# The last feed-forward part of a two-layer transformer kernel, taken token tile by token tile

**Trace summary.** The page is one execution under the profiler, slowest core; times in us unless marked ns, Lnnn a source line. Parts: engine busy times, 40 slices in busy tenths (PEclk is TensorE's granted clock), DMA queues, the critical chain, the costliest instruction groups (busy, mean ns, idle before and its releaser), DMA issues.

```text
span 148.3 us, 3830 instructions; the slowest of 8 cores (147.2 to 148.3 us)
## 1 busy us (share of the span) xinstructions
PE 135.7 (91%) x1160; PEld 96.0 (65%) x1163; DVE 93.5 (63%) x207; ACT 93.8 (63%) x184; POOL 41.1 (28%) x54
## 2 busy tenths in 40 slices
PE   4988999999999998888889799999999979999992
PEld 1346677876777765366647468766677735499792
DVE  5505889999998574785768978168873133213752
ACT  1725376898667689947579967995788920123810
POOL 7360000004057920002600005999950100000000
PEclk9999999999999999999999999999999999999999
DMA  3858999980000000000000000000000000000002
GB/s 74 214 155 192 336 272 329 339 223 24 0 4 0 0 4 0 2 7 0 2 0 0 0 4 0 0 7 0 4 2 0 4 0 0 4 0 0 0 4 71
DMA packets 3442, 8.45 MB, mean 57 GB/s; under 512 B 768, under 2 KB 1408, under 8 KB 2912
## 3 DMA queue, kind: packets, MB, share of 16 engines
q1 hardware_dynamic: 2848, 7.62, 17.5%
q10 hardware_dynamic: 576, 0.59, 1.5%
HBM read 7.95 MB, written 0.26 MB: 55 GB/s over the span
## 4 chain that ended last, share of the span: by engine, by line
PE 76%; issue 6%; DVE 6%; DMA 4%; ACT 4%; POOL 1%; ACTq 0%; DVEq 0%; POOLq 0%
PE PS L1185 12%; PE PS L1222 12%; PE PS L1242 10%; DMA wk_s<-wk 4%; PE PS L1649 4%; PE PS L1071 4%; PE PS L1083 4%; PE PS L1120 3%; PE PS L1196 3%; PE PS L1166 3%; PE PS L1680 3%; PE PS L1106 2%; PE PS L1256 2%; PE PS L1302 2%; DVE mneg L753 2%
## 5 line engine op out<-in xcount | busy, mean ns | idle before, releaser
L753 DVE TENSOR_REDUCE mneg<-PS 128x1 f32<-128x512 f32 x64 | 41.9, 687 | 9.3 <-PE PS L1185 7.8
L452 ACT ACTIVATE prob<-PS 128x512 f32<-128x512 f32 x64 | 35.3, 598 | 10.2 <-PE PS L1222 8.8
L1185 PE MATMUL PS<-KS,QS 128*128 128x512 f32 x64 | 26.3, 444 | 1.3 <-DVE mneg L753 0.6
L1222 PE MATMUL PS<-QS,KS 128*128 128x256 f32 x128 | 26.1, 310 | 0.1
L1222 PEld LDWEIGHTS PS<-QS,KS 128*128 128x128 f32 x128 | 19.5, 189 | 5.0 <-issue 4.1
L1242 PE MATMUL PS<-prob,VS 128*32 128x128 f32 x512 | 18.6, 277 | 1.0 <-ACT prob L452 0.7
L395 ACT ACTIVATE QS<-PS 64x512 fp32r<-64x512 f32 (+1 forms) x24 | 14.1, 589 | 5.0 <-PE PS L1166 2.9
L254 POOL TENSOR_TENSOR rs<-rs,mhalf 128x1 f32<-128x1 f32 x6 | 3.7, 609 | 48.2 <-DVE rs L794 48.2
L1242 PEld LDWEIGHTS PS<-prob,VS 128*32 128x32 f32 x512 | 12.7, 109 | 6.1 <-issue 5.1
L1185 PEld LDWEIGHTS PS<-KS,QS 128*128 128x128 f32 x64 | 11.6, 187 | 7.3 <-issue 5.9
L1071 PE MATMUL PS<-idle 128*128 128x512 bf16 x44 | 12.8, 441 | 2.0 <-DVE idle L708 1.9
(11 more groups left out here) (157 smaller groups left out, 220.2 us busy)
## 6 DMA issues: line engine op xcount, KB each, us to landing
W<-ffn_w SPq DMA_DIRECT2D x2, 1024.0 KB, 15.7
w1f<-ffn_w SPq DMA_DIRECT2D x1, 1024.0 KB, 7.7
w2f<-ffn_w SPq DMA_DIRECT2D x1, 1024.0 KB, 10.8
ctxT_s<-ctxT SPq DMA_DIRECT2D x2, 256.0 KB, 6.7
wv_s<-wv SPq DMA_DIRECT2D x2, 256.0 KB, 6.6
wo_s<-wo SPq DMA_DIRECT2D x2, 256.0 KB, 11.3
BRf<-ranks_out SPq DMA_DIRECT2D x1, 480.0 KB, 17.1
X<-x SPq DMA_DIRECT2D x1, 256.0 KB, 3.5
```

What stands on the lines that cost most here:

```text
L452: A.activation(probs[T % len(probs)][:, GH * b:GH * (b + 1), :].rearrange("p a t -> p (a t)"), PS[:, S2_BANKS[i % len(S2_BANKS)], :], ACT. ...
L753: V.tensor_reduce(mneg[:, N % 2, j // 2, col:col + 1], PS[:, q % 2, :], AX.X, ALU.max, negate=True).then_inc(s1_read, 1)
L1185: mm(PS[:, q % 2, :], QS[:, PIECES * hh + j, tokens(t)], KS[:, p, :], start=True, stop=True).then_inc(s1_full, 1)
L1222: last = mm(PS[:, S2_BANKS[i % len(S2_BANKS)], pp * TQ:(pp + 1) * TQ], KS[:, p, tt * P:(tt + 1) * P], QS[:, 2 * p:2 * p + 2, tokens(t)], s ...
```

**Starting point.**

| What | Value |
| --- | --- |
| Time, median of 3 runs | 150.15 us (149.89 to 150.97) |
| The profiled execution's own time, and its span | 149.93 us, 148.3 us |
| Busy share of the span: TensorE, its weight loads, VectorE, ScalarE, GpSimd | 91%, 65%, 63%, 63%, 28% |
| Granted TensorE clock of the eight cores | 0.997 to 1.000 |
| TensorE's share of the chain that ended last | 76% |
| Idle-tile matmuls after 118 us: count, busy | 29 recorded, 7.1 us |

**Computes.**

```python
def _mole(x, W, b, A, Bm, Rw):
    gates = softmax(einsum('bsd,de->bse', x, Rw))
    base = einsum('bsd,dh->bsh', x, W) + b
    z = einsum('bsd,edr->ebsr', x, A)          # 3 experts, rank 8
    zg = z * transpose(gates, (2, 0, 1))[..., None]
    return base + (1 / 8) * einsum('ebsr,erh->bsh', zg, Bm)

def _L1_ffn_ref(x, ...):                        # x: 256 wide, hidden: 1024 wide
    return _mole(relu(_mole(x, W1, b1, A1, B1, R1)), W2, b2, A2, B2, R2)

x = x + tanh(g_xattn[1]) * _L1_xattn_ref(_layernorm(x), ctx, ctx, ...)
x = x + tanh(g_ffn[1]) * _L1_ffn_ref(_layernorm(x), ...)
```

**Modification.** The feed-forward functions of the last part take a tile, and work on 128 token columns at a time, each tile with semaphores and PSUM banks of its own. The first tile's pieces stand where the 30 idle-tile matmuls stood, and the rest of its pieces between those of the second tile. The hidden values of the first tile go to a buffer that was free, those of the second to one probability buffer. On VectorE and ScalarE several functions are split into single steps. The lists of all engines are put in another order in the attention layers too, and two feed-forward functions of the first layer (`up`, `hidden_columns`) are split in halves; none of the operations there changes. Below are the banks, the ends of the lists of ScalarE and VectorE, the new functions on TensorE, and the end of its list.

```diff
-H_BANKS = (0, 1, 3, 4)
-Z_BANK = 5
-Y_BANKS = (6, 2)
+H_BANKS = ((0, 1), (5, 6))
+Z_BANKS = (4, 2)
+Y_BANKS = (3, 7)
...
-        hid1 = prob[:, 0:2].rearrange("p n a t -> p (n a t)").rearrange("p (k t) -> p k t", k=HT)
+        hid1 = (hid0[:, :].rearrange("p (k t) -> p k t", k=HT), prob[:, 0])
...
+            z_rows(0, 0)
             attention_columns(1, 1, 0)
+            z_gate(0, 0)
             attention_columns(1, 1, 1)
+            z_stacked(0, 0)
+            relu(0)
+            hidden_high(0, 0)
             columns(2, 1, xTh, xh_done)
...
+            z_rows(0, 1)
+            z_rows(1, 0)
+            hidden_high(0, 1)
+            z_gate(0, 1)
+            z_stacked(0, 1)
+            z_gate(1, 0)
+            relu(1)
+            hidden_high(1, 0)
+            hidden_high(1, 1)
+            z_rows(1, 1)
+            z_gate(1, 1)
+            z_stacked(1, 0)
+            z_stacked(1, 1)
...
+            denominators(6)
             low_columns(0)
             normalise(6)
+            denominators(7)
             normalise(7)
+            z_maximum(0, 0)
+            z_sum(0, 0)
+            z_weigh(0, 0)
+            z_high(0, 0)
+            z_low(0, 0)
             residual(5)
+            statistics(5)
+            mean_variance(5)
+            variance(5)
             norm(5)
             low_columns(1)
...
+            relu(0)
+            z_maximum(0, 1)
+            z_sum(0, 1)
+            z_weigh(0, 1)
+            hidden_low(0, 0)
+            z_high(0, 1)
+            z_maximum(1, 0)
+            z_low(0, 1)
+            z_sum(1, 0)
+            hidden_low(0, 1)
+            relu(1)
+            z_weigh(1, 0)
+            hidden_low(1, 0)
+            hidden_low(1, 1)
+            z_maximum(1, 1)
+            z_high(1, 0)
+            z_sum(1, 1)
+            z_low(1, 0)
+            z_weigh(1, 1)
+            z_high(1, 1)
+            z_low(1, 1)
+            final_sum(0)
+            final_sum(1)
...
+            def z_rows(n, t):
+
+                if n == 0:
+                    pe.wait_ge(xl_done, t + 1)
+                    pe.wait_ge(ld["AR"], DMA)
+                    pe.wait_ge(exp_done, 2 * UNITS - (1, 0)[t])
+                    w, r = [AR[:, k, :] for k in (0, 1, 0, 1)], [raw(x[:, k, tokens(t)]) for x in (xTh, xTl) for k in range(KT)]
+                else:
+                    w, r = [AR[:, KT + k, :] for k in range(HT)], [hid1[t][:, k, :] for k in range(HT)]
+                for k in range(len(r)):
+                    if n and k % 4 == 0:
+                        pe.wait_ge((relu_act, relu_dve)[k // 4][t], 1)
+                    c = ZC * (k % 4)
+                    last = mm(PS[c:c + ZC, Z_BANKS[t], 0:P], w[k], r[k], start=(k < 4), stop=(k + 4 >= len(r)),
+                              tile_position=(0, c))
+                last.then_inc(z_full[t], 1)
+
+            def z_tokens(n, t):
+
+                pe.wait_ge(z_read[t], n + 1)
+                pe.wait_ge(ld["ident4"], DMA)
+                mm(PS[:, Z_BANKS[t], 0:ZC], zTs[:, tokens(t)], ident4[:, :], start=True, stop=True).then_inc(zt_full[t], 1)
+
+            def z_gated(n, t):
+
+                pe.wait_ge(zg_ready[t], n + 1)
+                E.transpose(PS[0:ZC, Z_BANKS[t], 0:P], zG[:, t, :], ident[:, :]).then_inc(zgt_full[t], 1)
+
+            def hidden(t, b):
+                return PS[:, H_BANKS[t][b // 4], b % 4 * P:(b % 4 + 1) * P]
+
+            def up_base(t, b):
+
+                pe.wait_ge(xl_done, t + 1)
+                if b == 0:
+                    pe.wait_ge(w1_lo, 4)
+                if t == 0 and b == 0:
+                    pe.wait_ge(s1_read, 2 * UNITS)
+                if t and b == 0:
+                    pe.wait_ge(u_ready, 2 * GROUPS)
+                if t and b == 4:
+                    pe.wait_ge(att_ready, 2 * GROUPS)
+                for k in range(KT):
+                    for w, xp in ((W1h, xTh), (W1l, xTh), (W1h, xTl)):
+                        mm(hidden(t, b), w[:, k, b * P:(b + 1) * P], xp[:, k, tokens(t)],
+                           start=(b % 4 == 0 and k == 0 and w is W1h and xp is xTh), stop=False)
+
+            def up_rank(t, p):
+
+                pe.wait_ge(br_ready, 1)
+                pe.wait_ge(z_lo[t], 1)
+                pe.wait_ge(z_stack[t], 1)
+                for b in range(4 * p, 4 * p + 4):
+                    last = mm(hidden(t, b), BR[:, b * P:(b + 1) * P], ZS[:, tokens(t)], start=False, stop=(b % 4 == 3))
+                last.then_inc(h_full[t], 1)
+
+            def down_high(t, p):
+
+                pe.wait_ge(hid_hi[t], p // 2 + 1)
+                if p == 0:
+                    pe.wait_ge(w2_hi, 2)
+                    pe.wait_ge(w2_lo, 4)
+                    pe.wait_ge(exp_done, 2 * UNITS - (2, 0)[t])
+                for k in (2 * p, 2 * p + 1):
+                    for w in (W2h, W2l):
+                        mm(PS[:, Y_BANKS[t], 0:D], hidh[:, k, tokens(t)], w[:, k, :],
+                           start=(k == 0 and w is W2h), stop=False)
+
+            def down_low(t, p):
+
+                pe.wait_ge(hid_lo[t], p // 2 + 1)
+                for k in (2 * p, 2 * p + 1):
+                    mm(PS[:, Y_BANKS[t], 0:D], hidl[:, k, tokens(t)], W2h[:, k, :], start=False, stop=False)
+
+            def finish(t):
+
+                pe.wait_ge(z_lo[t], 2)
+                pe.wait_ge(z_stack[t], 2)
+                mm(PS[:, Y_BANKS[t], 0:D], ZS[:, tokens(t)], BR[:, HID:HID + D],
+                   start=False, stop=True).then_inc(y_full, 1)
...
             times_v(31)
-            keep_clock(3, 1)
+            z_rows(0, 0)
             attention_columns(1, 1, 0)
+            up_base(0, 0)
             transpose_products(7)
-            keep_clock(3, 1)
+            z_tokens(0, 0)
+            up_base(0, 1)
+            up_base(0, 2)
             attention_columns(1, 1, 1)
-            keep_clock(3, 1)
+            up_base(0, 3)
+            z_gated(0, 0)
             output(1, 1)
-            keep_clock(6, 1)
-            keep_clock(9, 1)
+            up_base(0, 4)
+            up_rank(0, 0)
+            up_base(0, 5)
+            up_base(0, 6)
+            up_base(0, 7)
             columns(2, 1)
-            keep_clock(6, 1)
-            pe.wait_ge(xl_done, QT)
-            pe.wait_ge(ld["AR"], DMA)
-            pe.wait_ge(ld["ident4"], DMA)
...
-            z_rows(0)
-            up_base(0)
-            z_tokens(0)
-            for b in range(1, 5):
-                up_base(b)
-            z_gated(0)
-            for b in range(5, HT):
-                up_base(b)
-            stacked(0)
-            for b in range(HT):
-                up_rank(b)
...
-            z_rows(1)
-            pe.wait_ge(w2_hi, 2)
-            pe.wait_ge(w2_lo, 4)
-            down_high(0, range(0, 4))
-            z_tokens(1)
-            down_high(0, range(4, HT))
-            down_high(1, range(0, 4))
-            z_gated(1)
-            down_high(1, range(4, HT))
-            for t in range(QT):
-                down_low(t)
-                if t == 0:
-                    stacked(1)
-                mm(PS[:, Y_BANKS[t], 0:D], ZS[:, t * P:(t + 1) * P], BR[:, HID:HID + D],
-                   start=False, stop=True).then_inc(y_full, 1)
+            up_rank(0, 1)
+            down_high(0, 0)
+            down_high(0, 1)
+            up_base(1, 0)
+            z_rows(0, 1)
+            z_rows(1, 0)
+            up_base(1, 1)
+            z_tokens(0, 1)
+            up_base(1, 2)
+            up_base(1, 3)
+            up_base(1, 4)
+            z_tokens(1, 0)
+            z_gated(0, 1)
+            up_base(1, 5)
+            up_base(1, 6)
+            up_base(1, 7)
+            up_rank(1, 0)
+            up_rank(1, 1)
+            down_high(0, 2)
+            down_high(0, 3)
+            z_rows(1, 1)
+            z_gated(1, 0)
+            down_low(0, 0)
+            down_low(0, 1)
+            down_low(0, 2)
+            z_tokens(1, 1)
+            down_high(1, 0)
+            down_high(1, 1)
+            down_high(1, 2)
+            down_high(1, 3)
+            z_gated(1, 1)
+            down_low(0, 3)
+            down_low(1, 0)
+            finish(0)
+            down_low(1, 1)
+            down_low(1, 2)
+            down_low(1, 3)
+            finish(1)
```

More of the change, by code:

```diff
@@ L377, in _ @@
             low_w1(2)
+            low_w1(3)
+            high_w2(0)
+            rank_rows()
+            high_w2(1)
+            rstd(4)
+            low_w2(0)
             low_w2(1)
-            low_w1(3)
-            high_w2(1)
             low_w2(2)
             low_w2(3)
-            rstd(4)
             rstd(5)
@@ L588, in _ @@
             hidden_columns(0)
+            load_gelu(1)
             attention_columns(0, 1, 0)
@@ L875, in clip_weights, with z_maximum, z_sum, z_weigh @@
                 V.tensor_scalar(w[:, :, :], w[:, :, :], -1.0, 1.0, ALU.max, ALU.min).then_inc(wquant, 1)
+            def z_maximum(n, t):
+                dve.wait_ge(zt_full[t], n + 1)
```

(207 more changed lines are left out.)

459 lines of the change are left out of this document (204 added, 255 removed).

**After the run.** Run time went down by 0.83%.

The changed kernel takes 149.38 us (median of 8 executions, 148.98 to 149.65) against 150.49 us measured beside it. Over all executions the ratio is 0.9917, with a 95% interval of 0.9888 to 0.9946. It is faster by 0.8%, about two fifths of the 2.0% that were forecast.

What follows compares the result with a forecast made beforehand. After the last attention, a chain of short steps, then TensorE for 16.7 us, was taken as the bound; -3.0 - 1.3 + 1.0 = -3.3 us, part held back for reordered lists, gave 147.2 us, between 144.6 and 150.4 us.

Steps and rivals of the forecast that it cites:

- The last part was summed to become 3.3 us shorter: After the second tile's last attention: -3.0 us of work, -1.3 us from narrow matmuls at 0.10 us, +1.0 us of delay.
- What bounds the kernel there: After the second tile's last attention: short steps through all engines, then TensorE from 128.79 to 145.5 us, working 16.7 us.
- The narrow matmul at 0.10 us: Second tile's up-projection: 56 matmuls with 128 columns, at 0.10 us instead of 0.123 us each, save another 1.3 us.
- The lower bound of time in proportion to columns: A 128-column matmul streaming in proportion to columns would take about 0.07 us; then the 56 save 3 us.
- 13.7 us of TensorE's work left: After the second tile's columns: 56 narrow matmuls, 40 of the down-projection and low-rank steps, 3.0 us less than 16.7 us.
- both terms: Second tile's stretch: 3.0 us less work with narrow matmuls at full price, plus 1.3 us from their price of 0.10 us.
- The relu gap: TensorE's gap of about 0.6 us for the first relu in the last stretch, claimed to be filled.
- A delay of 1.0 us: Twelve and six matmuls ahead of the second tile's attention transpose and output matmul delay the chain by some 1.0 us.
- The strongest way to the other side: Narrow matmul at 0.142 us or more, blocks delaying the chain by 2 us: 151 us; slower by over 1% had chance 0.16.

**Why the prediction was wrong.**

The forecast was 147.2 us, a gain of 3.0 us, with a chance of 62% for more than 1%; measured were 149.38 us and a gain of 0.8%. Two steps failed. The last part was summed to become 3.3 us shorter and became 2.35 us shorter; and the time was taken to follow the span, which it did not. The main cause of the small gain: one 16 KB block of TensorE instructions, which now moves 2.3 us after the end of the recorded span (from the first to the last instruction), took 1.1 us of the 2.35 us back. With the 15 idle matmuls at the start of the kernel cut into 60 narrower ones, which is 90 more TensorE instructions and the only edit, that block moved inside the span, the time beyond the span fell from 2.75 to 1.64 us, and the kernel took 148.29 us, 0.983 of before (0.977 to 0.989, three executions). With 105 waits added there instead the kernel became slower, but that block moved inside the span too, and 1.65 us lay beyond it.

Point by point:

- *What bounds the kernel there* was right: a chain of short steps, then TensorE for 16.85 us (the 16.7 us of the prediction leaves out the last matmul). After the change TensorE works almost without a pause through both: from 119.0 to 143.6 us it is busy for 24.45 of 24.6 us.
- *The narrow matmul at 0.10 us, so that 56 of them save another 1.3 us*, was mis-sized. One with 128 columns takes 0.113 us where one with 256 took 0.123 us, so the 56 save 56 x 0.010 = 0.6 us. Halving the columns saved less than a tenth of the price. The lower bound of time in proportion to columns, given as 0.07 us though half of 0.123 us is 0.06 us, was far off; the forecast should have stood nearer to the price of the wide one.
- *13.7 us of TensorE's work left once the second tile's normalised columns are there, against 16.7 us before*, 3.0 us less, was mis-sized too. From its first base matmul to the last matmul the second tile's stretch is 14.15 us, with the cheaper narrow matmul already in it; before, the stretch took 16.85 us. The difference is 2.70 us where 4.3 us had been summed for both terms. By the chain of waits the 56 narrow matmuls take 6.46 us of it (5.6 us at 0.10 us each), the down-projection 5.33 us in 42 matmuls (40 had been counted, 4.9 us at 0.123 us), and the small low-rank steps 2.32 us, where the sum of 13.7 us leaves 1.9 us for them: they were not halved, as the first tile's second low-rank chain stands in this stretch as well. The relu gap of 0.61 us did fill, with down-projection work of the first tile.
- *A delay of 1.0 us by the pieces ahead of the attention transpose and the output matmul* came out smaller: the second tile's last transpose begins 7.87 us after the last attention matmul instead of 7.72 us, and the second tile's stretch starts 0.35 us later in all. So the last stretch has -2.70 + 0.35 = -2.35 us, where the sum was -3.3 us.
- *The sum was taken for the change of the time*, with only the reordered lists held back for. The lists needed nothing: alone, with the old last part, they gave a ratio of 1.0008, and the new last part on the old lists gave 0.9916, as much as the whole change. The step that failed here is the tacit one that the time follows the span. Before, the time is the longest span plus 1.59 to 1.69 us in each of 24 executions; in the changed kernel it is that plus 2.75 us in the median, from 1.86 to 3.12 us.
- *The strongest way to the other side*, a narrow matmul of 0.142 us and a chain delayed by 2 us, did not happen: 0.113 us, and 0.35 us.

How the block sets the time can be read in three profiled executions that show it late: the last late block ends at 149.47, 149.88 and 149.27 us after its core's span began (in the changed kernel, in the same kernel with the old order of the lists up to the last attention, and in the changed kernel with eight idle matmuls added at 55 us), and these executions' own times are 148.98, 149.39 and 148.78 us, each 0.49 us less. The late block shows on seven, three and three of eight cores, each time 2.2 to 2.3 us after that core's span ended.

Two rivals fell. Sixteen more semaphores in the kernel before (the change brings 16 more) left 1.67 us beyond the span. Idle matmuls that kept the clock at its upper level at 57 us, where five of the profiled execution's eight cores had fallen to half of it for some 3 us, shortened the median of the longest span by 0.45 us and left 2.96 us beyond it.

The Trainium skill's page "Runtime: NRT & Kernel Launch", section "Instruction fetch mechanics", says that each engine's instructions are refilled in 16 KiB blocks of 256 instructions, and that crossing a block is mostly hidden. The trace agrees for TensorE's queue in size (16,384 bytes, about 255 recorded instructions apart on average) and for the eleven blocks inside the span: on core 4 TensorE is busy for 69% to 100% of the time of each. The block behind the span was not hidden and cost 1.1 us.

Open is what makes a block late. In the two kernels where the twelfth block moved inside the span it did so behind 3,035 to 3,056 recorded TensorE instructions; the changed kernel has 3,006, so its twelfth would have to be brought on by what runs after the span, which the trace does not record. But the kernel before, brought to 3,003 recorded instructions by cutting its idle matmuls narrower, showed no late block and 1.78 us beyond the span, and brought to 3,018 by waits it showed none and 1.77 us. The count alone does not decide it, and why these two lie 0.1 us above the kernel before is open too.

That float32 matmuls with 128 columns are held by their weight loads, one for each matmul as before, is argued and not shown by a run of its own. The traces fit it: weight loads are busy for 22.4 of the last stretch's 24.0 us, and idle matmuls in bfloat16 with 128 columns, each with a weight load too, came every 0.056 us at the upper clock.

**What to carry to other kernels.**

Compare the time with the longest span, in several executions, before explaining a gain that is smaller than the span promises: here 1.1 of 2.35 us were lost where the chain of waits does not look, and 90 more idle instructions brought them back. When work is split into tiles to fill a gap, price the split matmul near the whole one until a row shows otherwise. A gap filled with real work is worth what the second stretch loses, not what the gap measured.

**What the runs showed of the hardware that was not expected.**

A block of instructions that moves after the span is part of the measured time: 2.75 us beyond the span with it, 1.65 us without. A wait on a semaphore that is long raised isn't free on TensorE: at the lower clock, seven behind each idle matmul stretched its pace from 0.43 to 0.78 us, about 0.05 us each. 105 of them at the start delayed the first key matmul by 5.7 us, although the engine waits for weights there without them, and the clock rose at 17.0 us instead of 6.4 us. At the upper clock, matmuls with 128 moving columns and full 128 x 128 weights in float32 cost 0.113 us, those with 256 columns 0.123 us; idle matmuls in bfloat16 with 128 columns came every 0.056 us.
